# Swapping the order of the two attention products in every slot: scores before turned scores

**Profiler page.** The page is one execution under the profiler, slowest core; times in us unless marked ns, Lnnn a source line. Parts: engine busy times, 40 slices in busy tenths (PEclk is TensorE's granted clock), DMA queues, the critical chain, the costliest instruction groups (busy, mean ns, idle before and its releaser), DMA issues.

```text
span 1883.1 us, 30984 instructions
## 1 busy us (share of the span) xinstructions
PE 1641.3 (87%) x9842; PEld 1265.3 (67%) x9843; DVE 844.4 (45%) x1940; ACT 781.8 (42%) x1581; POOL 514.8 (27%) x825
## 2 busy tenths in 40 slices
PE   5688889898729999999999936799989999999987
PEld 3456556666418888888888823577767777777765
DVE  6577777788740000000000035456555556565542
ACT  1356656666502222222222214455444444545431
POOL 2325545555340000000000024333333434332000
PEclk7899999999969999999999967899999999999999
DMA  5554445454441222121221144333222232332100
GB/s 152 164 133 134 127 125 135 127 143 134 142 148 37 84 81 86 39 81 33 86 86 33 38 112 137 94 81 77 77 77 77 77 84 76 85 88 65 32 10 13
DMA packets 130742, 169.93 MB, mean 90 GB/s; under 512 B 15024, under 2 KB 106944, under 8 KB 129856
## 3 DMA queue, kind: packets, MB, share of 16 engines
q1 hardware_dynamic: 108624, 120.51, 24.1%
q0 software_dynamic: 12208, 38.55, 6.1%
q10 hardware_dynamic: 9792, 9.44, 1.4%
HBM read 108.65 MB, written 55.59 MB: 87 GB/s over the span
## 4 chain that ended last, share of the span: by engine, by line
PE 70%; DVE 8%; issue 7%; ACT 4%; DMA 3%; POOL 2%; SPq 1%; ACTq 0%; DVEq 0%; POOLq 0%
PE ps L1045 13%; PE ps L1070 12%; PE ps L1054 7%; PE ps L1036 6%; PE ps L1145 6%; PE ps L739 6%; PE ps L858 4%; PE ps L844 4%; PE ps L834 3%; PE ps L873 2%; PE ps L893 2%; PE ps L1129 2%; DVE mx L1518 1%; DMA Qst<-qk_parts 1%; DMA oT<-oT 1%
## 5 line engine op out<-in xcount | busy, mean ns | idle before, releaser
L1518 DVE TENSOR_REDUCE mx<-ps 128x2 f32<-128x512 f32 x512 | 349.0, 689 | 193.6 <-PE ps L834 169.6
L1227 ACT ACTIVATE pr<-ps 128x512 f32<-128x512 f32 x512 | 296.0, 599 | 111.3 <-PE ps L844 100.1
L1070 PE MATMUL ps<-xnT,ew 128*128 128x256 f32 x1024 | 251.6, 390 | 42.0 <-DVE hid L1724 27.8
L1045 PE MATMUL ps<-hid,ew 128*128 128x256 f32 x1152 | 255.3, 380 | 1.3 <-ACT hid L1302 1.2
L834 PE MATMUL ps<-Kst,Qst 96*128 96x256 bf16 x1024 | 202.9, 281 | 54.2 <-DVE mx L1518 27.1
L1705 DVE TENSOR_TENSOR ey<-ps,eb 128x512 f32<-128x512 f32 x36 | 24.9, 692 | 500.8 <-PE ps L1054 500.8
L1070 PEld LDWEIGHTS ps<-xnT,ew 128*128 128x128 f32 x1024 | 186.4, 192 | 85.7 <-DVE hid L1724 39.3
L1045 PEld LDWEIGHTS ps<-hid,ew 128*128 128x128 f32 x1152 | 216.0, 190 | 30.9 <-ACT hid L1302 3.0
L844 PE MATMUL ps<-Qst,Kst 120*128 120x256 bf16 x1024 | 201.0, 278 | 28.8 <-ACT pr L1227 26.9
L844 PEld LDWEIGHTS ps<-Qst,Kst 120*128 120x128 bf16 x1024 | 89.1, 99 | 113.3 <-ACT pr L1227 40.1
L834 PEld LDWEIGHTS ps<-Kst,Qst 96*128 96x128 bf16 x1024 | 98.0, 100 | 83.8 <-DVE mx L1518 32.0
(11 more groups left out here) (234 smaller groups left out, 2212.5 us busy)
## 6 DMA issues: line engine op xcount, KB each, us to landing
qk_parts<-parts SPq DMA_DIRECT2D x64, 384.0 KB, 2.7
Kst<-qk_parts SPq DMA_DIRECT2D x64, 192.0 KB
Qst<-qk_parts SPq DMA_DIRECT2D x64, 192.0 KB
ex<-expert_in SPq DMA_DIRECT2D x37, 256.0 KB, 2.7
expert_out<-ey ACTq DMA_DIRECT2D x36, 256.0 KB, 2.1
Kst<-qk_parts SPq DMA_DIRECT2D x64, 128.0 KB
Qst<-qk_parts SPq DMA_DIRECT2D x64, 128.0 KB
ew<-in_W POOLq DMA_DIRECT2D x16, 512.0 KB, 6.8
```

Source lines behind the costliest of these rows:

```text
L1045: last = mm(bank(2 + m, 0), w2[:, k, m * P:m * P + P], hid[:, 0, k, :], start=k == 0, stop=k == MB - 1)
L1070: last = mm(bank(b, u), Wgu[:, k, lo:lo + P], n2T[:, k, :], start=k == 0, stop=k == KB - 1)
L1227: go(pr[:, h % 8, :, :].rearrange("p a s -> p (a s)"), bank(T_BANK + h % 2), ACT.Exp, scale=SCALE).then_inc(a.exp_done, 1)
L1518: v.reduce_max(mx[:, :, h], two(S_BANK + h % 2), axis=AX).then_inc(a.s_max, 1)
```

**Timings so far.**

- time, median of 3 runs: 1882.77 us (1882.38 to 1884.42)
- the profiled execution: its time, its span: 1885.44 us, 1883.1 us
- TensorE matmul busy: 1641.3 us (87%)
- VectorE busy: 844.4 us (45%)
- ScalarE busy: 781.8 us (42%)
- 60 to 640 us (phase a, mostly): TensorE, VectorE, ScalarE busy of 580 us: 475.33, 362.01, 303.07 us
- 1180 to 1800 us (phase c, mostly): the same of 620 us: 579.73, 351.44, 302.00 us
- scores: mean of one matmul, idle before: 281 ns, 54.2 us
- turned scores: mean of one matmul, idle before: 278 ns, 28.8 us

**Task.**

```python
# layer 0
attn = softmax(einsum('bhid,bhjd->bhij', q, k) / sqrt(HD), axis=-1)
coh = sigmoid(tanh(comb @ Wc1.T + bc1) @ Wc2.T + bc2).transpose(0, 2, 1)
mod = attn * coh[..., None]
mod = mod / (mod.sum(-1, keepdims=True) + 1e-08)
mod = (1.0 - fi) * mod + fi * fa[:, None, :, None]
out = einsum('bhij,bhjd->bhid', mod, v)        # then @ Wout.T + bout
# layer 3
attn = einsum('blhd,bmhd->bhlm', q, k) / scale
p = softmax(attn, axis=-1)
o = einsum('bhlm,bmhd->blhd', p, v)            # then @ Wo.T
```

**Change tried.** In each slot of both attention phases TensorE issues the scores of batch i first and the turned scores of batch i-1 second. Nothing else differs; VectorE's and ScalarE's programs stay as they were.

```diff
@@ phase a
                 for h in range(H):
+                    if i.has(0):
+                        scores(A, i, h)
                     if i.has(-1):
                         turned(A, i.at(-1), h)
-                    if i.has(0):
-                        scores(A, i, h)
                     if i.is_(0) and h == 9:
                         pe.wait_ge(w0_in, 16)
                     between(h)
@@ phase c
                 for h in range(H):
+                    if i.has(0):
+                        scores(C, i, h)
                     if i.has(-1):
                         turned(C, i.at(-1), h)
-                    if i.has(0):
-                        scores(C, i, h)
                     between(h)
```

**Effect.** About level: a run takes 0.29% less time than it did.

The kernel with the change takes 1876.68 us (median of 20 runs, 1870.68 to 1883.73); the kernel before took 1882.38 us beside it (20 runs, 1878.26 to 1888.67). The ratio is 0.9971, with a 95% interval of 0.9960 to 0.9982: 3.4 to 7.5 us faster. The profiled execution took 1877.6 us, its span is 1876.0 us, 7.1 us under the span of before.

What follows compares the result with a forecast made beforehand. The prediction took VectorE's row from slot 10's maximum to the cut of V to set the projection's start; about 0.4 us less in each of 13 full iterations, 5.3 us in all, led to 1878 us, range 1872.5 to 1884.

Steps and rivals of the forecast that it cites:

- The slots in which the scores fill a wait: First phase, slots 5 and 6: scores run inside TensorE's waits for exponentials (0.95 and 0.34 us); what follows comes 0.22 us sooner.
- The four stops: TensorE's waits in a full first-phase iteration: slot 5 0.95 us, slot 6 0.34, slot 0 0.77 and another 0.27.
- The scores that open slot 10: First phase, slot 10: scores now open the slot, so VectorE's maximum comes another 0.22 us sooner.
- Slot 0: First phase: turned product moves from before the scores' 0.77 us wait into the 0.27 us wait for V; projection no later.
- The sum: First phase: an iteration loses about 0.4 us; 13 full iterations (3 to 15) give 5.3 us.
- The second phase: No gain at the gate products' waits; at the pipeline's start, where scores wait for loads, a loss up to 1 us.
- The partial iterations: Iterations other than the 13 full ones (3 to 15): may give or cost some tenths of a us.
- The way to slower: Exponential 0 starts over 1 us later; if ScalarE delays cuts of K and Q 0.4 us an iteration, 1888 us.

**Why the prediction was right, and where it was not.**

The main cause, measured: a full iteration of the first phase takes 27.05 us for 27.50, which over 13 iterations is 5.8 us, and it comes for the most part from two of its 16 slots. What sets the period is a loop through TensorE, ScalarE and VectorE: the projection of K in slot 0, ScalarE's work on K and Q, the turned (transposed) scores of slot 6, VectorE's maximum of slot 10, VectorE's row of work to the cut of V, and the next projection. Only what shortens a link of this loop is gained, and the swap shortens one, from the turned scores of slot 6 to the maximum of slot 10, by 0.44 us (7.08 to 6.64). With the order swapped in slots 6 and 10 of that phase alone this link took 6.71 us and the iteration 27.04 us (0.09 us of this gain lies in VectorE's row of work). With it swapped in the 14 others alone the link stayed at 7.08 us and the iteration took 27.43 us, and the kernel 1884.2 us against 1882.6, no faster.

- **The slots in which the scores fill a wait.** The prediction said that in slots 5 and 6 the scores would run inside TensorE's wait for ScalarE's exponentials and bring what follows 0.22 us forward, and took one such step, from slot 6, into its sum. That held for slot 6: swapped alone it took the period to 27.33 us. In slot 5 nothing comes of it: its wait fell from 0.95 to 0.73 us, and the next one, of small rank products for a copy by ScalarE, rose from 0.28 to 0.50 us. The four stops that the prediction counted left out this one.
- **The scores that open slot 10.** It said that the maximum there starts another 0.22 us sooner. Swapped alone, that slot moved the maximum by 0.21 us and the period to 27.18 us; the other 0.10 us of this lie in VectorE's row behind the maximum.
- **Slot 0.** It said that the turned scores would move from before VectorE's wait into the wait for V at no price. So it was: the projection starts 0.80 us after the cut of V begins, 0.79 before. It gives nothing either: with slot 0 left as it was and slots 6 and 10 swapped, it is 0.80 us too.
- **The sum.** 13 full iterations at 0.4 us were said to give 5.3 us (the product is 5.2); the iteration gives 0.45 us, and the measured ratio of 0.9971 is 5.5 us. That the two agree so well has some luck in it: single times of one kernel lie up to 10 or 13 us apart, and the two terms told next can't be told from this scatter.
- **The second phase.** No gain in its full iterations was said, and they stayed at 43.58 us. The loss at its start was put at up to 1 us, for scores that wait for loads. No run shows this loss. The second phase took 3.1 us longer in the trace of the whole change, but 1.8 us of that arise before its first attention product, where a projection of eight matmuls ran at a granted clock of 0.50 and took 3.78 us for 1.99. With its own swap alone the phase took 788.2 us, against 787.1 to 788.1 in six traces with the old order. That kernel was slower by 0.2 to 5.6 us, and why stays open. The wait for loads varied from 15.7 to 20.5 us between kernels whose order there is the same.
- **The partial iterations.** They were to give or cost some tenths. The first phase ended 9.2 us sooner in the trace, 5.8 us of which are the full iterations; with that phase alone swapped it was 7.8 us. But single iterations differ by 0.6 to 1.7 us between traces whose order is the same (the first phase ended 1.2 us sooner where it had not been touched), so what the partial ones give can't be told.
- **The way to slower.** The fear was that ScalarE, which gets exponential 0 later, hands that on to its cuts of K and Q. It does not: from the projection of K to the turned scores of slot 6, the link that runs through these cuts, the time is 11.33 us before and after.

TensorE's strict order is what the case turns on. Before, the scores of slot 5 started only 0.23 us behind the turned scores that had waited 0.95 us; with the scores first they start 1.11 us ahead of the turned scores (310.37 and 311.48). The Trainium skill (PSUM — Partial Sum Buffer, section Engine vs sequencer instructions) says that matmuls start and complete in program order. The trace agrees.

**What to carry to other kernels.**

When two independent pieces stand together in an in-order queue, put first the one whose inputs are there when the other one waits; but find the loop that sets the period first, for here 2 slots of 16 gave 0.37 of the 0.44 us in the link that counts, and the 14 others alone none of it. A wait that is shortened in front of another wait gives nothing, as in slot 5. And a loop of a pipeline is best compared link by link, start to start in the two traces: the links add up to the hundredth of a microsecond, while single times scatter by several microseconds.

**What the runs showed of the hardware.**

VectorE's small product of the coherence with the row sums (16 columns, L1532, or L1534 in the kernels with chosen slots) takes 0.24 us in some kernels and 0.17 in others in the iterations compared here, and that is most of the 0.07 to 0.10 us in which its row of work differs. It goes with the start of GpSimd's first indirect DMA issue of the iteration. All engines' timelines of the kernel after the change, and then of the kernel with slot 10 alone swapped:

```profile
322.68 0.24 DVE L1532 SCALAR_TENSOR_TENSOR cs<-cohT,den 128x16 f32<-128x16 f32 x1
322.70 1.04 POOL L667 DMA_INDIRECT expert_in<-x2g,posi  x1 [0.17 <-issue]
```

```profile
353.08 0.17 DVE L1534 SCALAR_TENSOR_TENSOR cs<-cohT,den 128x16 f32<-128x16 f32 x1
353.32 1.04 POOL L667 DMA_INDIRECT expert_in<-x2g,posi  x1 [0.17 <-issue]
```

Where the issue starts 0.02 to 0.03 us behind the product, the product takes 0.23 or 0.24 us (before, after, first phase alone, slot 6 alone). Where it is over by then (slot 10, slots 6 and 10), or starts 0.15 us behind the issue (the other 14 slots), it takes 0.17 or 0.18. In later iterations of the kernel before, where the issue starts 0.04 us behind (382.63 and 382.67), the product takes 0.17 us too. The Trainium skill (SBUF — State Buffer, section SBUF: two separate sides) tells of a port pair that GpSimd shares with VectorE's instructions of a two-port mode or, against a GpSimd instruction that reads SBUF, with two SBUF inputs: the one that starts first has it for the whole instruction, and the other one waits. The rows here look otherwise: the product that starts first is the one that gets longer, by 0.07 us, and the one that starts 0.15 us behind an issue of 1.04 us does not wait for its end. No run tried the cause, or whether that rule bears on such an issue.

The granted clock of TensorE at the start of the second phase differs between traces, ahead of anything that the change reorders in this phase: with the same instructions, after a wait of 15.6 or 15.7 us for VectorE, it was 0.50 over the first 19 us in the trace of the whole change and 0.70 over the first 17 us in that of the kernel before. In this time the transposes behind it came 1.8 us later, a third of the 5.5 us that the whole change gives.
